# Shift rows by DMA from the row tile on the chip into the query stacks

**Profiler page.** The page is one execution under the profiler, slowest core; times in us unless marked ns, Lnnn a source line. Parts: engine busy times, 40 slices in busy tenths (PEclk is TensorE's granted clock), DMA queues, the critical chain, the costliest instruction groups (busy, mean ns, idle before and its releaser), DMA issues. The chain is left out here.

```text
span 1825.7 us, 41223 instructions
## 1 busy us (share of the span) xinstructions
PE 1616.6 (89%) x15350; PEld 1431.7 (78%) x15350; DVE 1223.6 (67%) x3570; ACT 1108.6 (61%) x2760; POOL 623.8 (34%) x1192
## 2 busy tenths in 40 slices
PE   6766766999999999999999999999957899998875
PEld 5555655999999999998999999999945677776664
DVE  4468874776676677677667757766645677787753
ACT  2378864767766666675766667577633555555542
POOL 1458862222222222222222223232211343443332
PEclk9778986999999999999999999999978999999997
DMA  5479885033113303312320330330003444444430
GB/s 153 132 198 256 242 248 167 25 94 94 45 53 93 88 9 94 94 33 65 94 69 28 94 95 13 85 76 3 2 32 110 139 152 130 135 132 138 139 96 18
DMA packets 100544, 180.81 MB, mean 99 GB/s; under 512 B 16110, under 2 KB 78958, under 8 KB 92494
## 3 DMA queue, kind: packets, MB, share of 16 engines
q1 hardware_dynamic: 99910, 176.60, 34.7%
q10 hardware_dynamic: 432, 1.57, 0.2%
HBM read 110.88 MB, written 78.25 MB: 104 GB/s over the span
## 5 line engine op out<-in xcount | busy, mean ns | idle before, releaser
L965 POOL TENSOR_TENSOR ya<-ey,e 128x32 f32<-128x32 f32 x768 | 283.4, 380 | 752.7 <-ACT e L1002 747.7
L1222 PE MATMUL ps<-ey 128*128 128x144 f32 x3072 | 415.0, 288 | 3.0 <-DVE ey L1096 2.7
L1222 PEld LDWEIGHTS ps<-ey 128*128 128x128 f32 x3072 | 387.4, 190 | 13.7 <-DVE ey L1096 13.1
L1002 ACT ACTIVATE e<-ps 128x288 f32<-128x288 f32 x768 | 296.9, 419 | 143.1 <-PE ps L1222 110.0
L1246 PE MATMUL ps<-gu,e 128*128 128x144 f32 x2560 | 346.5, 289 | 0.4 <-DVE gu L1084 0.4
L1246 PEld LDWEIGHTS ps<-gu,e 128*128 128x128 f32 x2560 | 322.6, 190 | 10.0 <-issue 9.3
L1015 ACT ACTIVATE ey<-ps 128x288 f32<-128x288 f32 x640 | 248.7, 411 | 99.1 <-PE ps L1246 69.2
L1084 DVE SCALAR_TENSOR_TENSOR gu<-ey,e 128x256 f32<-128x256 f32 x640 | 270.6, 423 | 0.0
L1096 DVE SCALAR_TENSOR_TENSOR ey<-ey,ya 128x32 f32<-128x32 f32 x640 | 115.3, 189 | 189.7 <-ACT ey L1015 171.7
L1081 DVE SCALAR_TENSOR_TENSOR gu<-e,ey 128x32 f32<-128x32 f32 x768 | 158.7, 211 | 80.9 <-ACT e L1002 76.7
L1419 ACT ACTIVATE pT<-ps 128x768 f32<-128x768 f32 x128 | 103.7, 811 | 159.8 <-PE ps L1622 159.7
(11 more groups left out here) (195 smaller groups left out, 2954.1 us busy)
## 6 DMA issues: line engine op xcount, KB each, us to landing
k_scratch<-expo SPq DMA_DIRECT2D x16, 1024.0 KB, 4.7
k2n<-k_scratch SPq DMA_DIRECT2D x16, 1024.0 KB, 11.5
qstk<-tok_parts SPq DMA_DIRECT2D x16, 768.0 KB, 5.6
kstk<-tok_parts SPq DMA_DIRECT2D x16, 768.0 KB, 8.3
tok_parts<-partsb SPq DMA_DIRECT2D x32, 384.0 KB, 2.6
tok_parts<-partsb SPq DMA_DIRECT2D x32, 256.0 KB, 2.9
tok_parts<-tok_parts SPq DMA_DIRECT2D x28, 256.0 KB, 7.3
tok_parts<-partsa SPq DMA_DIRECT2D x18, 384.0 KB, 3.0
```

The source lines that it names most:

```text
L965: pool.tensor_tensor(ya[:, a], ey[:, a, :, P:EW], e2[:, a, :, P:EW], ALU.add).then_inc(ya_done, 1)
L1002: act.activation(e2[:, a], prod(a)[:, :, 0:EW], ACT.Copy).then_inc(sq_act, 1)
L1222: last = pe.matmul(prod(a)[:, i, 0:EW], ey[:, a, i, 0:P], ey[:, a, i, :], start=True, stop=True)
```

**Starting point.**

| what | value |
|---|---|
| median of 3 runs | 1828.44 us (1821.32 to 1829.13) |
| profiled execution, its own time | 1827.4 us |
| span from the first to the last instruction | 1825.7 us |
| mean granted TensorE clock | 0.952 of full speed |
| busy: TensorE, VectorE, ScalarE, GpSimd | 89%, 67%, 61%, 34% of the span |
| DMA share of the chain that ended last | 4% |
| "DMA shift<-nrow" in that chain | 2% |
| second layer's attention | from about 1340 us to the end of the span |

**Reference program.**

```python
h = tok(x)                                     # (16, 256, 256)
h = h + nystrom_attention(layernorm(h))        # L0: 128 landmarks per head
h = h + ternary_ffn(layernorm(h))              # L0
h = h + causal_attention(layernorm(h))         # L1
h = h + fourier_ffn(layernorm(h))              # L1

# L0 attention, per head: Q_lm, K_lm are means over pairs of tokens
kernel_1 = softmax(Q @ K_lm.T)
kernel_2 = softmax(Q_lm @ K_lm.T)
kernel_3 = softmax(Q_lm @ K.T)
X = (kernel_1 @ iterative_inv(kernel_2, n_iter=6)) @ (kernel_3 @ V)

# L1 attention, per head
scores = (q @ k.T + causal_mask) / sqrt(16)
out = softmax(scores) @ v
```

**Modification.** Before, the rows were stored from the tile on the chip into a scratch tensor in memory (`shift0`, `shift1`), SyncE waited until the store had landed, and loaded the scratch into partitions 96 and 97 of the stack. After, each of the two rows (in the first layer also each of three groups of queries) goes by a transfer of its own from 16 partitions of the tile, 256 B each, directly into one partition of the stack. The scratch tensors, their semaphore and the wait on it are gone; the counts that TensorE waits for follow the new number of transfers (in the first layer 6 instead of 1 store and 3 loads, in the second 2 instead of 1 store and 1 load).

```diff
-        shift0 = scratch("shift0", [NB, SHIFT, 3, H, P], BF16)
-        shift1 = scratch("shift1", [NB, 2, SHIFT, HALF, NT, P], BF16)
...
         def shifts(sp, b):
 
             sp.wait_ge(nrow_done, b + 1)
-            sp.dma_start(shift0[b].rearrange("x c h l -> (x c h) l"), nrown[:]).then_inc(nrow_stored, 16)
-            sp.wait_ge(nrow_stored, b * 16 + 16)
-            sp.dma_start(qlstk[STACK:FULL], shift0[b, :, 0]).then_inc(shift_loaded, 16)
-            for i in range(NT):
-                sp.dma_start(qstk[STACK:FULL, :, i * P:(i + 1) * P], shift0[b, :, 1 + i]).then_inc(shift_loaded, 16)
+            for x in range(SHIFT):
+                for c in range(3):
+                    stack = qlstk[STACK + x:STACK + x + 1, :, :] if c == 0 else \
+                        qstk[STACK + x:STACK + x + 1, :, (c - 1) * P:c * P]
+                    sp.dma_start(stack, nrown[(x * 3 + c) * H:(x * 3 + c + 1) * H, :]).then_inc(shift_loaded, 16)
...
                         if g == 0:
-                            pe.wait_ge(shift_loaded, (b + 1) * (16 * 3))
+                            pe.wait_ge(shift_loaded, (b + 1) * (16 * 3 * SHIFT))
...
                         if has(c):
                             sp.wait_ge(nrow_done, 2 * c + f + 1)
-                            sp.dma_start(shift1[c, f].rearrange("x h i l -> (x h i) l"), nrow[f][:]).then_inc(nrow_stored, 16)
-                            sp.wait_ge(nrow_stored, (2 * c + f + 1) * 16)
-                            sp.dma_start(stacks[c % 2][0][STACK:FULL, f * HALF:(f + 1) * HALF, :],
-                                         shift1[c, f].rearrange("x h i l -> x h (i l)")).then_inc(shift_loaded, 16)
+                            for x in range(SHIFT):
+                                row = stacks[c % 2][0][STACK + x:STACK + x + 1, f * HALF:(f + 1) * HALF, :]
+                                sp.dma_start(row.rearrange("x h (i l) -> x (h i) l", l=P),
+                                             nrow[f][x * HALF * NT:(x + 1) * HALF * NT, :]).then_inc(shift_loaded, 16)
...
                             if u % (PR // 2) == 0:
-                                pe.wait_ge(shift_loaded, (2 * b + u // (PR // 2) + 1) * 16)
+                                pe.wait_ge(shift_loaded, (2 * b + u // (PR // 2) + 1) * (16 * SHIFT))
```

More of the change, by code:

```diff
@@ L473, in attention_out @@
             dve.tensor_tensor(h[:, rows, :], h[:, rows, :], xo[:], ALU.add).then_inc(done, 1)
-        nparts_done, npart_step, nrow_ps, nrow_done, nrow_stored, shift_loaded = (sem("ny_" + n) for n in (
-            "nparts_done", "npart_step", "nrow_ps", "nrow_done", "nrow_stored", "shift_loaded"))
+        nparts_done, npart_step, nrow_ps, nrow_done, shift_loaded = (sem("ny_" + n) for n in (
+            "nparts_done", "npart_step", "nrow_ps", "nrow_done", "shift_loaded"))
         def maxima_parts(dve, b):
@@ L1285, in build @@
                      "parts_stored", "stk0_loaded", "stk1_loaded", "s_ps", "nmax_done", "npart_step", "nparts_done",
-                     "nrow_ps", "nrow_done", "nrow_stored", "shift_loaded", "st_ps", "exp_done", "pv_ps", "xT_done",
+                     "nrow_ps", "nrow_done", "shift_loaded", "st_ps", "exp_done", "pv_ps", "xT_done",
                      "xo_ps", "out_step", "h_done", "clear", "four_ps", "bias_done", "res_done", "stored", "va_done", "causal_done")
@@ L1290, in build @@
              parts_stored, stk0_loaded, stk1_loaded, s_ps, nmax_done, npart_step, nparts_done,
-             nrow_ps, nrow_done, nrow_stored, shift_loaded, st_ps, exp_done, pv_ps, xT_done,
+             nrow_ps, nrow_done, shift_loaded, st_ps, exp_done, pv_ps, xT_done,
              xo_ps, out_step, h_done, clear, four_ps, bias_done, res_done, stored, va_done, causal_done) = (sem("tl_" + n) for n in names)
```

**Effect.** About level: a run takes 0.44% less time than it did.

With both layers' shifts going directly the kernel took 1820.71 us (median of 20 runs, 1814.46 to 1825.48), and before 1827.99 us in runs on the same chips; the ratio is 0.9956, 95% interval 0.9945 to 0.9967. By that ratio it is 8.0 us less (6.0 to 10.1). The profiled execution took 1822.95 us, its span is 1821.2 us.

A forecast was written before the change was run, and what follows sets the result against it. It took the path from softmax shifts to transposed logits to bind where it ends last, in the second layer; 7 us there plus perhaps 1 us in the first gave about 8 us less, 1820.5 us, range 1812 to 1832.

The forecast's parts named there:

- The load back is what leaves the path: Second layer's attention: removing the 1.57 us load back, less 0.4 us for one added issue, saves about 1.2 us per element.
- SyncE standing free sooner: With SyncE's wait between store and load back removed, the out store and second half's loads are issued earlier; no separate size.
- How many elements gain: Second layer: about 6 elements where the shift ends the chain gain 1.1 us each, 7 us.
- The first layer: First layer's shifts: perhaps 1 us gained, where TensorE had waited 2.2 us in 3 waits for shift rows.
- The strongest way to the other side: Sixteen 256 B pieces into one partition land 1.5 us slower in each of 15 elements, 22 us in all, giving 1850 us.

**Why the prediction was right in its total and wrong in two of its parts.**

The main cause of the 8.0 us: in the second layer the shift rows land about 1.4 us earlier, because the load back from memory is gone, and TensorE hardly waits for them any more (10.3 us in 8 waits before, 1.6 us in 2 after). With the second layer's part of the change alone the kernel is 11.0 us faster (8.6 to 13.5). No run delayed the landing of the direct rows alone; that the landing is what counts rests on these waits and on the run with SyncE held, below. The first layer's part alone costs 5.3 us (2.9 to 7.5). About 3 us of that are seen from its second element to its last (907.0 us, before 903.9), where six transfers take longer to issue than the store and three loads that they replace; the rest is not traced to a cause. The two parts add up to 5.7 us, and 8.0 us (6.0 to 10.1) were measured for both together: the same within these intervals.

- **The load back is what leaves the path: right.** In one element before, a shift's store landed 4.61 us after its issue, behind two stack loads of 384 KB each, and the load back took another 1.57 us, 6.2 us in all. In the same element after, each of the two direct transfers lands about 4.2 us after its own issue behind the same loads, and the second 4.8 us after the first was issued. That is 1.4 us earlier, where the prediction took 1.2 us. The issues and landings of the kernel after, 1647.4 to 1649.8 us (KB each, median us to landing):

```profile
kstkb<-tok_parts SPq DMA_DIRECT2D x1, 384.0 KB, 4.9
...
qstk<-nrow SPq DMA_DIRECT2D x2, 4.0 KB, 4.2
```

  Where nothing stands ahead of them in the queue, at 1659 to 1661 us, they take 1.7 us:

```profile
qstk<-nrow SPq DMA_DIRECT2D x2, 4.0 KB, 1.7
```

  The Trainium skill, page "DMA: Bandwidth & Descriptors", section "Queues, rings and completion order", says that each DMA engine takes a ring's descriptors in their order. By that rule a small transfer issued behind large ones starts after them; the trace agrees, with 4.2 us against 1.7 us.

- **SyncE standing free sooner: named, but not what counts.** With a wait put back that holds SyncE until the direct transfers have landed, and with the first layer left as it was, the kernel took 1812.87 us, 14.3 us less than before; the output store and the second half's loads were then issued as late as before the change, 4.90 and 5.35 us after the shift.

- **How many elements gain: too few.** The prediction took 1.1 us from about 6 elements, 7 us. In the chain of the kernel before, the load back stands in 9 elements, and in the trace with only the first layer changed, whose second layer is that of before, in 11; that layer took 392.2 us in one and 397.5 us in the other, against 381.1 to 383.9 us in the four traces with direct transfers. Shared over 9 elements, the 8.3 us between 392.2 and 383.9 us are 0.9 us each: the size per element was a little high, and the step that failed is the count, with one trace taken for its size.

- **The first layer: wrong in sign.** The prediction gave it a gain of about 1 us, and took an issue at 0.43 us, that of a stack load. It counted the added issue of the second layer and left the first layer's six unadded. They take 0.57 to 0.59 us each in the median, 3.7 us together, and the last lands 1.7 us after its issue. Before, the one store was issued in 0.31 us and landed in 1.4 us, and the three loads were issued in 0.86 us. In a steady element TensorE has other work until about 4.9 us after ScalarE began to copy the rows into the row tile, and then needs them. By the landings in the traces the last row was in place 4.0 us after that moment before the change, and 5.1 us after it with six transfers: TensorE's weight loads then wait a little in nearly every element (15 waits over 16 elements), where they had waited in 3. With three transfers of 32 rows in place of six of 16 the last row is in place after 3.7 us, the wait is gone and the kernel is 13.0 us faster than before, where with six it is 8.0 us faster.

- **The strongest way to the other side** was that the direct pieces land 1.5 us later than the way through memory did, in all elements. In the second layer they land earlier. In the first layer the last of them does land later, by about 1.1 us (5.1 against 4.0 us), but TensorE's other work covers most of it, and a steady element loses 0.17 us; three transfers with the same pieces lose nothing, so the number of issues is the reason and not the pieces.

The predicted total, 1820.5 us, stands beside 1820.71 us because the gain of the second layer was set too low and the loss of the first was missed, and the two nearly cancel. That they meet so closely is luck.

**What to carry to other kernels.**

Take a copy out of the path where a wait on it ends last; here a transfer from the chip straight to its place on the chip brings the rows 1.4 us earlier, and an element that had waited the full time for them became about 1.1 us shorter (26.2 to 25.06 us), as another wait then ends last. Count the issues that a change adds in every stage that it touches, also in the stage that seemed not to matter: the six small transfers here hold the queue for 3.7 us, and with the rows in the order of their targets three do the same in 2.0 us. Two changes of one kind in two stages are best timed apart, since their sum can hide a loss.

**What the hardware showed that was not expected.**

The issue on SyncE of a direct transfer of 16 rows of 256 B into one partition takes 0.57 to 0.59 us in the median, and of 32 rows into two partitions 0.62 to 0.68 us. The store of all 96 rows from the same tile to memory was issued in 0.31 us. So twice the rows add 0.03 to 0.11 us to an issue, and six times the rows with memory as the other end take half the time: here the price of an issue is mostly the transfer's own, and it goes more by where and how the transfer ends than by its bytes. Whether the place or the shape of the target sets it is not shown.
